# Weight folds and half of the weight mixing moved beside the first score rows of a grouped attention

### What does this kernel compute?

```python
x = fwht(x * SU_ug) / SCALE
x_up = x @ W_up.T * (Wscale_ug[:INTER] * SCALE)
x_gate = x @ W_gate.T * (Wscale_ug[INTER:] * SCALE)
x = jax.nn.silu(x_gate) * x_up
x = fwht(x * SU_dp) / SCALE
x = x @ W_down.T * (Wscale_dp * SCALE)
```

### What was edited?

The folds leave the projection block and run on GpSimd at the start of the score block. Only the five up units stay ahead of the rows there, and GpSimd takes their low parts. The four down units follow rows 15, 17, 19 and 21 (16 rows are one half unit), in the bank of PSUM that the value products use later; ScalarE copies their high parts between its other work, and GpSimd takes their low parts after each split of the second half unit. The maxima of the first half unit are turned later in TensorE's order (three of four), so that they come after the folds. The loads for the up units are issued before those for the down units.

```diff
@@ token_features, sync
                 sp.dma_start(wv[:, :, :], wv_dram).then_inc(v_in, 16)
                 for rows in K:
                     sp.dma_start(rows[ones_rows, :], krows).then_inc(ones_in, 16)
+                for dst, src in mix_loads:
+                    sp.dma_start(dst, src).then_inc(mix_in, 16)
                 for dst, src in down_loads:
                     sp.dma_start(dst, src).then_inc(down_in, 16)
-                for dst, src in mix_loads:
-                    sp.dma_start(dst, src).then_inc(mix_in, 16)
 
@@ token_features, gpsimd
-            def fold(j):
-                level, x = divmod(j, 2)
-                if j == 0:
-                    pool.wait_ge(down_in, 16 * len(down_loads))
-                if x == 0 and level:
-                    pool.wait_ge(folded, 2 * level)
-                out, a, b, op = folds[level][x]
-                nc.gpsimd.tensor_tensor(out, a, b, op).then_inc(folded, 1)
...
-                if split and i:
-                    fold(i - 1)
-            if split:
-                fold(NW - 1)
@@ grouped_attention, the order of the steps
-                for slot, at in enumerate(MAXIMA):
+                for slot, at in enumerate(MAXIMA if h else [max(at, 24 + slot) for slot, at in enumerate(MAXIMA)]):
...
+            for k in range(DOWN):
+                row = ("row", *divmod(2 * (4 * NQ + 2 * k) - 1, PER))
+                steps.insert(steps.index(row) + 1, ("down", 0, k))
@@ gpsimd
+                for j in range(EARLY, UP):
+                    pool.wait_ge(mix_high, j + 1)
+                    nc.gpsimd.tensor_tensor(up_place(1, j), full[j % 4][:, :], up_place(0, j).bitcast(F32),
+                                            ALU.subtract).then_inc(mix_low, 1)
+                pool.wait_ge(down_in, 16 * len(down_loads))
+                for level, pair in enumerate(folds):
+                    if level:
+                        pool.wait_ge(folded, 2 * level)
+                    for out, a, b, op in pair:
+                        nc.gpsimd.tensor_tensor(out, a, b, op).then_inc(folded, 1)
                 for h in range(NH):
                     for slot in range(4):
                         split(h, slot)
+                        if h == 1:
+                            pool.wait_ge(down_high, slot + 1)
+                            nc.gpsimd.tensor_tensor(down_place(w2[1], slot), full[slot][:, :],
+                                                    down_place(w2[0], slot).bitcast(F32),
+                                                    ALU.subtract).then_inc(down_low, 1)
@@ tensor
+                def mix_down(k):
+                    if k == 0:
                         pe.wait_ge(folded, 2 * len(folds))
-                    if j >= 3:
-                        pe.wait_ge(mix_read, j - 2)
-                    out = Eb[:, j % 3, :]
-                    if j < UP:
-                        for x, (lhs, rhs) in enumerate(up_terms(j)):
-                            mm = nc.tensor.matmul(out, lhs, rhs, start=(x == 0), stop=(x == DC - 1))
                     else:
-                        c = 2 * (j - UP)
-                        mm = nc.tensor.matmul(out, had[:, 2, :], wdn[:, c:c + 2, :].rearrange("p c n -> p (c n)"),
-                                              start=True, stop=True)
-                    mm.then_inc(mixed, 1)
+                        pe.wait_ge(down_read, 2 * k)
+                    nc.tensor.matmul(Ob[:, :], had[:, 2, :], down_place(wdn, k),
+                                     start=True, stop=True).then_inc(down_mixed, 1)
...
-                    if kt == 0 and half == 0 and h >= 1:
-                        pe.wait_ge(out_read, h)
+                    if kt == 0 and half == 0:
+                        pe.wait_ge(*((out_read, h) if h else (down_read, 2 * DOWN)))
...
-                for j in range(EARLY, MIX):
+                for j in range(EARLY, UP):
                     mix(j)
                 for kind, h, k in steps:
                     if kind == "row":
                         row_half(h, k // 2, k % 2)
                     elif kind == "max":
                         max_rows(h, k)
+                    elif kind == "down":
+                        mix_down(k)
@@ scalar
+                    nc.scalar.activation(up_place(0, j), full[j % 4][:, :], ACT.Copy).then_inc(mix_high, 1)
+
+                def copy_down(k):
+                    act.wait_ge(down_read, 2 * (k + 1))
+                    nc.scalar.activation(down_place(w2[0], k), full[k][:, :], ACT.Copy).then_inc(down_high, 1)
+
+                copied = 0
                 for i, (kind, h, k) in enumerate(ring):
+                    while copied < DOWN and steps.index((kind, h, k)) > steps.index(("down", 0, copied)):
+                        copy_down(copied)
+                        copied += 1
@@ vector
+                def down(k):
+                    dve.wait_ge(down_mixed, k + 1)
+                    dve.wait_ge(mix_low, UP - DOWN + k + 1)
+                    out, c = full[k], DC + 2 * k
+                    for x in range(2):
+                        nc.vector.scalar_tensor_tensor(out[:, x * D:(x + 1) * D], Ob[:, x * D:(x + 1) * D],
+                                                       su[:, c + x:c + x + 1], sc2[:, :],
+                                                       ALU.mult, ALU.mult).then_inc(down_read, 1)
+
+                for j in range(EARLY, UP):
                     dve.wait_ge(mixed, j + 1)
-                    if j >= 4:
+                    if j >= EARLY + 4:
                         dve.wait_ge(mix_low, j - 3)
-                    out, acc = full[j % 4], Eb[:, j % 3, :]
-                    if j < UP:
-                        nc.vector.scalar_tensor_tensor(out[:, :], acc, *up_scales(j),
-                                                       ALU.mult, ALU.mult).then_inc(mix_read, 1)
-                        return
-                    c = DC + 2 * (j - UP)
-                    nc.vector.scalar_tensor_tensor(out[:, 0:D], acc[:, 0:D], su[:, c:c + 1], sc2[:, :],
-                                                   ALU.mult, ALU.mult).then_inc(mix_half, 1)
-                    dve.wait_ge(mix_half, j - UP + 1)
-                    nc.vector.scalar_tensor_tensor(out[:, D:2 * D], acc[:, D:2 * D], su[:, c + 1:c + 2], sc2[:, :],
+                    nc.vector.scalar_tensor_tensor(full[j % 4][:, :], Eb[:, j % 3, :], *up_scales(j),
                                                    ALU.mult, ALU.mult).then_inc(mix_read, 1)
-
-                def mix_rest(j):
-                    dve.wait_ge(mix_high, j + 1)
-                    nc.vector.tensor_tensor(mix_place(1, j), full[j % 4][:, :], mix_place(0, j).bitcast(F32),
-                                            ALU.subtract).then_inc(mix_low, 1)
-
-                for j in range(EARLY, MIX + 1):
-                    if j < MIX:
-                        evict(j)
-                    if j > EARLY:
-                        mix_rest(j - 1)
+                dve.wait_ge(down_in, 16 * len(down_loads))
...
+                        k, late = divmod(h * 4 * NQ + r - 4 * NQ + 1, 2)
+                        if 0 <= k < DOWN and not late:
+                            down(k)
```

More of the change, by code:

```diff
@@ L1324, in token_features @@
             (Vx, wv_dram, qs, ks, K, krows, ones_rows, part, last_stored,
-             down_loads, down_in, mix_loads, mix_in, folds, folded, early) = grouped
+             mix_loads, mix_in, down_loads, down_in, early) = grouped
             XT = s.sb("XT", [P, DC, TOK])
@@ L1779, in grouped_attention, with up_place, down_place @@
         UP, DOWN = DC * (2 * FF // 512), FC * D // 512
-        MIX, EARLY = UP + DOWN, 3
-        def mix_place(part, j):
-            if j < UP:
-                n, ci = divmod(j, DC)
-                return w1[part][:, ci, n * 512:(n + 1) * 512]
-            return w2[part][:, 2 * (j - UP):2 * (j - UP) + 2, :].rearrange("p c n -> p (c n)")
+        EARLY = 3
+        def up_place(part, j):
+            n, ci = divmod(j, DC)
+            return w1[part][:, ci, n * 512:(n + 1) * 512]
+        def down_place(w, k):
+            return w[:, 2 * k:2 * k + 2, :].rearrange("p c n -> p (c n)")
         def up_terms(j):
@@ L1794, in up_scales @@
             return su[:, ci:ci + 1], sc1[:, n * 512:(n + 1) * 512]
-        mix_units = [(up_terms(j), *up_scales(j), mix_place(0, j), mix_place(1, j)) for j in range(EARLY)]
+        mix_units = [(up_terms(j), *up_scales(j), up_place(0, j), up_place(1, j)) for j in range(EARLY)]
         Q = [o.sb(f"Q{i}", [P, 2, NQ, 512], BF16) for i in range(SLOTS)]
@@ L1801, in grouped_attention @@
                                       slice(MROW, MROW + 3), part, last_stored,
-                                      down_loads, down_in, mix_loads, mix_in, folds, folded,
+                                      mix_loads, mix_in, down_loads, down_in,
                                       (mix_units, mixed, mix_read, mix_high, mix_low)))
@@ L1825, in grouped_attention @@
```

(70 more changed lines are left out.)

### What does the profiler show before the change?

How to read it: one execution, slowest core, us unless ns; L and a number is a source line. 1 busy time by engine, 2 the same in 40 slices (tenths; PEclk the granted TensorE clock), 3 DMA queues, 4 the chain that set the end, 5 groups by cost and what they waited for, 6 DMA issues and landing times. The chain is left out here.

```text
span 1576.7 us, 31013 instructions; the slowest of 8 cores (1553.4 to 1576.7 us)
## 1 busy us (share of the span) xinstructions
PE 1482.6 (94%) x12086; PEld 1066.3 (68%) x12098; DVE 1042.1 (66%) x1994; ACT 894.2 (57%) x1846; POOL 386.3 (24%) x573
## 2 busy tenths in 40 slices
PE   5999999999998989988987999999999997999998
PEld 4999999999997754445732233333334896999997
DVE  4778778778665643356478899999972425566663
ACT  3777777777776511004322799999995312444442
POOL 3224224224223421212470111111110001333320
PEclk9999999999999996699996799999999887899999
DMA  3001000000000010000051000000000003222200
GB/s 106 34 14 35 34 14 35 32 17 28 1 1 1 1 48 2 3 9 1 29 178 67 16 27 27 27 27 27 2 1 8 1 1 105 83 82 81 81 28 8
DMA packets 17859, 52.04 MB, mean 33 GB/s; under 512 B 2857, under 2 KB 5417, under 8 KB 15154
## 3 DMA queue, kind: packets, MB, share of 16 engines
q1 hardware_dynamic: 17714, 50.05, 9.5%
HBM read 47.81 MB, written 2.23 MB: 32 GB/s over the span
## 5 line engine op out<-in xcount | busy, mean ns | idle before, releaser
L2066 DVE TENSOR_REDUCE ga5m_nm<-ga5m_M 128x1 f32<-128x1024 f32 x256 | 299.3, 1219 | 20.0 <-PE ga5m_M L1918 19.1
L2028 ACT ACTIVATE ga5m_pr<-ga5m_E 128x512 f32<-128x512 f32 x512 | 266.3, 606 | 12.3 <-PE ga5m_E L1960 10.2
L1918 PE MATMUL ga5m_M<-ga_K,ga_Q 48*128 48x512 bf16 x512 | 166.3, 406 | 8.1 <-DVE ga5m_nm L2066 7.1
L1960 PE MATMUL ga5m_E<-ga_Q,ga_K 51*128 51x512 bf16 x512 | 166.5, 389 | 1.1 <-ACT ga_Q L2022 0.2
L1987 PE MATMUL ga5m_O<-ga5m_pr,ga_Vx 128*32 128x256 f32 x2048 | 150.9, 390 | 0.0
L288 POOL TENSOR_TENSOR all_X<-all_X,at_part 128x512 f32<-128x512 f32 x64 | 82.5, 1290 | 260.3 <-ACT at_part L475 260.3
L602 DVE CUSTOM_DVE_ANT_0 at_S<-at_S,at_cap 128x128 f32<-128x128 f32 (+7 forms) x128 | 97.3, 760 | 19.2 <-PE at_S L333 19.2
L1960 PEld LDWEIGHTS ga5m_E<-ga_Q,ga_K 51*128 51x128 bf16 x512 | 41.1, 93 | 101.6 <-ACT ga5m_pr L2028 76.0
L483 ACT ACTIVATE at_prob<-at_S,at_nmin 128x128 f32<-128x128 f32 (+7 forms) x128 | 94.8, 740 | 1.7 <-DVE at_nmin L602 1.7
L1987 PEld LDWEIGHTS ga5m_O<-ga5m_pr,ga_Vx 128*32 128x32 f32 x2048 | 47.1, 109 | 70.9 <-issue 44.0
L1224 DVE TENSOR_TENSOR ff_hf<-ff_sil,ff_up 128x512 f32<-128x512 f32 (+1 forms) x56 | 36.3, 648 | 82.9 <-ACT ff_sil L1125 82.9
(11 more groups left out here) (481 smaller groups left out, 4399.9 us busy)
## 6 DMA issues: line engine op xcount, KB each, us to landing
at_raw<-in_pack SPq DMA_DIRECT2D x8, 1027.0 KB, 6.5
at_slope<-in_slopes SPq DMA_DIRECT2D x16, 512.0 KB, 4.2
at_raw_qk<-in_qk SPq DMA_DIRECT2D x16, 256.0 KB, 4.5
at_raw_vo<-in_vo SPq DMA_DIRECT2D x16, 256.0 KB, 4.4
ga_Q<-ga_qs SPq DMA_DIRECT2D x16, 192.0 KB
at_traw<-in_gu SPq DMA_DIRECT2D x8, 256.0 KB, 2.7
s_wug<-in_ug SPq DMA_DIRECT2D x1, 2048.0 KB, 15.7
ga_Q<-ga_qs SPq DMA_DIRECT2D x16, 128.0 KB
```

What stands on the lines that cost most here:

```text
L1918: mm = nc.tensor.matmul(Mb[i % 2][:, x * 512:(x + 1) * 512], Q[n % SLOTS][0:FULL, qh, slot, q0:q0 + P], K[n % SLOTS][0:FULL, x * 512:(x + ...
L1960: nc.tensor.matmul(Eb[:, i % 3, :], K[n % SLOTS][rows, kt * P:(kt + 1) * P], Q[n % SLOTS][rows, qh, slot, :], start=True, stop=True).then_ ...
L2028: nc.scalar.activation(pr[:, e % NR, :], Eb[:, i % 3, :], ACT.Exp, scale=scale).then_inc(emptied, 1)
L2066: nc.vector.tensor_reduce(nm[h % 2][:, r:r + 1], Mb[i % 2][:, :], AX.X, ALU.max, negate=True).then_inc(m_read, 1)
```

### How long did it take before?

| what | before |
|---|---|
| time, median of 3 runs | 1571.89 us (1567.74 to 1578.29) |
| the profiled execution: its time, and its span on the slowest core | 1578.46 us, 1576.7 us |
| spans of the eight cores | 1553.4 to 1576.7 us, granted clock 0.94 to 0.96 |
| projection block, granted clock from 808 to 828 us | 0.94 |
| from 828 to 836 us | 0.50 |
| from 836 to 851 us | 0.95 |
| from 851 to 862 us, and from 862 to 880 us | 0.50, 0.50 |
| from 880 to 920 us: busy | PE 39.73, DVE 35.55, ACT 36.44 of 40 us |
| first exponential of the score block | 878.22 us |
| row maxima, L2066 (128x1024 reduce) | x256, 1219 ns each |
| subtractions of the projection, L1571 (sources in SBUF) | x12, 671 to 4062 ns |
| fold, L1509 (128x1024, GpSimd) | x6, 2336 to 2812 ns |

### What happened to the run time?

Run time stayed within half a per cent, down by 0.43%.

The changed kernel takes 1563.41 us, the median of 20 runs, against 1570.74 us for the kernel before, also of 20 runs. The ratio is 0.9957, 95% interval 0.9938 to 0.9976: faster by 0.2 to 0.6%. The code differs in the fifth layer only. The table gives the stretches of that layer as the median of the eight cores of one profiled execution of each kernel, smallest and largest in brackets. Ahead of the projection block, where the two kernels are the same, these executions took 781.3 and 783.0 us: a difference of 1 to 2 us between single executions means little.

The account below looks back on a forecast made before the run. VectorE was taken to set both changed stretches, TensorE the limit from 880 us on. 7.8 + 1.5 + 7.2 - 5 = 11.5 us off 1571.9 gave 1560.4, predicted as 1561 us, range 1554 to 1570.

Parts of the forecast that it names:

- GpSimd's folds no longer hold VectorE's subtractions in the projection block: Projection block: twelve subtractions last up to 4062 ns beside folds, 671 at best, some 11 us too much.
- The forecast that the row maxima, which read PSUM, don't mind the folds: Score block: reductions reading PSUM are not held by folds, as a rotation took 0.67 us in mid-fold.
- The forecast's way to a slower kernel: Score block: folds hold reductions, losing up to 15.6 us; with 5 for down units, 1577.5 us; no chance of its own.
- The projection block, forecast 7.8 us shorter: Fifth layer's projection block: without folds, VectorE's remaining work counted from 815.6 us ends near 825, so 7.8 us go.
- TensorE's clock kept up from the projection block into the score block: Start of score block: shorter TensorE idling may keep the clock up, and the first up unit save about 1.5 us.
- the 3 forecast: Between projection and score blocks: TensorE idles 3 us instead of 10.36.
- The row maxima earlier: Score block: only five up units ahead, so the first reduction starts near 844.1 instead of 851.36 us, 7.2 sooner.
- 8.7 were forecast for the clock and the earlier maxima: Opening of score block: 1.5 us from the clock and 7.2 from the earlier first reduction, taken together.
- Four down units between row maxima: Score block: each costs VectorE 2 x 0.48 us, some wait for matmuls at clock 0.50; 5 us lost on the four.

### Why was the prediction right, and where its steps missed?

The forecast was 1561 us, range 1554 to 1570, within 1% of before. Measured were 1563.4 us, 7.3 less than the 1570.7 of before (ratio 0.9957, interval 0.9938 to 0.9976), against 11.5 forecast. The steps below are those of the forecast's sum.

**The main cause of the gain, as forecast: GpSimd's folds no longer hold VectorE's subtractions in the projection block.** A fold is an addition or subtraction of 128x1024 on the weights of the next layer; the change moved all six behind the block. With the folds put back between the projection units, the order of the loads with them and all else as changed, the kernel took 0.999 of the time before (0.9969 to 1.0011), so the net gain was gone. The twelve subtractions, both of whose sources lie in SBUF, last 671 ns at best; beside folds of 2.3 to 2.8 us they reached 4062 ns, and 1762 beside GpSimd's own shorter additions alone. Together they took 19.2 us before and with the folds put back, 12.1 without. The Trainium skill, "SBUF — State Buffer", section "SBUF: two separate sides", says that the port pair the two engines share is an exclusive lock, held for a whole instruction: an instruction of VectorE with two SBUF inputs and one of GpSimd that reads SBUF wait for each other. The trace agrees: the subtraction of 4062 ns lay beside an addition and a fold of GpSimd, one right behind the other, and ended 0.54 us after the fold.

**The forecast that the row maxima, which read PSUM, don't mind the folds: right.** Six folds ran beside them in 14.06 us, 2.34 each, and 16 maxima took 18.72 us, where they took 18.71 with the folds put back in the projection block. The folds ended at 852.5 us and TensorE began the first down unit, which needs them, at 854.4, so it didn't wait for them. The forecast's way to a slower kernel, maxima held by folds, did not come about.

**The projection block, forecast 7.8 us shorter: right on the core it was read from, too large for the chip.** On core 2 the block went from 50.4 to 42.8 us, 7.6 less. The median of the eight cores went from 49.3 to 45.2, and in the three other kernels without the folds there it was 43.9 to 45.0, against 50.1 with the folds put back: about 5 us. The step took one core's clock for all. With VectorE's backlog gone, the block follows TensorE, which on core 2 was busy for 30.00 of the 30 us from 790 to 820: the two cores with a granted clock of 0.81 from 800 to 830 us took 50 us, the four at 1.00 from 790 to 820 us 42.5 to 44.1.

**TensorE's clock kept up from the projection block into the score block, forecast 1.5 us: it did not come.** Between the blocks TensorE idled 4.42 us instead of 10.36, more than the 3 forecast, and the granted clock was still 0.72 from 826 to 832 us, just after it. The first mixed tile (of an up unit, four matmuls) was ready 2.97 us after the block's first matmul, against 3.5 on the same core before, but all five up units there took 10.52 us against 10.35.

**The row maxima earlier, forecast 7.2 us: about right.** The opening, from the score block's first matmul to the first row maximum, fell from 19.4 to 12.2 us, 7.2 together, where 8.7 were forecast for the clock and the earlier maxima. With the folds put back it was 12.4, so the folds have no part in it. How much of it comes from the down units' leaving and how much from giving the low parts to GpSimd was not tried.

**Four down units between row maxima, forecast to cost 5 us: this is the step that failed, in size and partly in cause.** A down unit is one float32 matmul of 128x512 on TensorE, recorded as a pair, and two scalings on VectorE. The step took VectorE as the limit, with 0.96 us of scaling each and something for the matmuls. The stretches in which the units now lie grew by 7.0 us: 5.5 from the first row maximum to the first exponential (26.9 to 32.4) and 1.5 behind it (322.2 to 323.7). With the matmuls and scalings left out these two stretches were 27.5 and 321.9 us, so the units cost 6.7 us, and the later row maxima next to nothing. With the scalings cut to 8 columns the first stretch stayed at 32.4. With one bf16 matmul of 0.61 us in place of each float32 pair of 2.07, they fell to 28.9 and 321.7. So TensorE sets most of the price. In this stretch its granted clock is 0.50, and the two matmuls for one row maximum take 1.03 to 1.08 us where VectorE's maximum takes 1.18: ahead of the units it idled only 0.19 us in each 2.35. A unit of 2.07 us finds no room there. In the kernel before, the same four pairs ran in 3.65 us, 0.91 each, at a granted clock near 1.00, ahead of the row maxima:

```profile
843.05 3.65 PE L1974 MATMUL ga5m_E<-s_wdn,s_had 128*128 128x512 f32 x8
```

So the 7.2 us that the row maxima won by starting earlier were given back by the units put between them (6.7 of the 7.0), and what is left is about what the folds had cost. The misses all ran the same way: by the medians of the cores 3.7 us in the projection block, 1.5 for the clock, 2.0 in the stretches of the down units. The time stayed in its range of 16 us because the range was wide, not because every term held. By the medians of the cores the layer became 4.9 us shorter, by the shortest cores 6.8; the ratio stands for 6.8 us, 3.8 to 9.7.

### What carries over to other kernels?

Before work is put between instructions of the engine that looks like the limit, read how much idle time the other engine has there at the clock it is granted there: beside 2.07 us of TensorE's work at clock 0.50, which cost most of its length, 0.96 us of VectorE's came for nothing. Long elementwise work of GpSimd cost less here beside VectorE instructions that read PSUM than beside those with two sources in SBUF: six folds of 2.34 us cost nothing beside row maxima, and about 5 us beside subtractions out of SBUF. Two moves in one change can cancel each other, so test the parts by themselves.

### What did the runs show of the hardware?

The granted clock of TensorE was 0.50 from 856 to 869 us although the engine was busy 13.00 of 13.00 us, as the profile models it, with the matmuls for the row maxima (48 rows of the array, 512 columns, bf16), the down units and the turning of the maxima. The Trainium skill, "TensorE: Matmul & The Clock Gate", section "Part 1: The HAM clock gate (the "warmup" mystery)", has 1.2 GHz as the state of an idle engine and 2.4 GHz as that of a busy one; 0.50 is that 1.2 GHz, but here the records show no idle time of the engine, and the measurement decides. Why the clock stayed down was not tried.

Beside the levels of 0.50 and 1.00 there was a third: cores 4 and 5 were granted 0.81 from 800 to 830 us, while cores 0, 1, 2 and 6, the last on the same die as 4 and 5, had 1.00 from 790 to 820.

The hold between VectorE and GpSimd seems to work both ways: in the projection block of the kernel before the median fold took 2789 ns, and beside the row maxima none took over 2337.
